# Two row gathers that skip rows against two that fetch every row

## The edit

In `prepare`, `inw` and `off` and the three instructions a chunk that fill them are gone, and `idf` is a plain copy of the source index. Both loops issue the same 880 indirect transfers without a bound, so each fetches all its 128 rows. The clearing of the buffers and POOL's wait for it are gone in both loops. Rows of edges outside the window are multiplied with zero, as before. Nothing else differs.

```diff
@@ prepare
                             then(nc.vector.tensor_scalar(rel[:, c, :], eidx[:, 1, c, :], win_col[:, c:c + 1], None, ALU.subtract))
-                            then(nc.vector.tensor_scalar(inw[:, c, :], rel[:, c, :], 0.0, None, ALU.is_ge))
-                            then(nc.vector.scalar_tensor_tensor(off[:, c, :], rel[:, c, :], float(P), inw[:, c, :],
-                                                                ALU.is_lt, ALU.mult))
-                            then(nc.vector.tensor_scalar(inw[:, c, :], off[:, c, :], -float(OUTSIDE), float(OUTSIDE),
-                                                         ALU.mult, ALU.add))
-                            nc.vector.tensor_tensor(idf[:, c, :], eidx[:, 0, c, :], inw[:, c, :], ALU.add).then_inc(masked, 1)
+                            nc.vector.tensor_copy(idf[:, c, :], eidx[:, 0, c, :]).then_inc(masked, 1)
@@ aggregate, POOL
-                        limit = pool.alloc_register("limit0")
-                        pool.reg_mov(limit, N - 1)
                         for s in range(STEPS):
                             u = s % U
-                            if s < U:
-                                pool.wait_ge(cleared, u + 1)
                             pool.wait_ge(ps_made, s + 1)
                             for g in range(G):
                                 m = s * G + g
                                 pool.indirect_dma_start(rows[:, u, g, :], None, y_d[0:N, :],
-                                                        bass.IndirectOffsetOnAxis(src_t[:, m:m + 1], 0),
-                                                        bounds_check=limit, oob_is_err=False).then_inc(rows_in[u], 16)
+                                                        bass.IndirectOffsetOnAxis(src_t[:, m:m + 1], 0)).then_inc(rows_in[u], 16)
@@ aggregate, DVE
-                        for u in range(U):
-                            nc.vector.memset(rows[:, u, :, :], 0.0).then_inc(cleared, 1)
@@ attend, POOL: the same edit, with kv and kv_d
@@ attend, ACT
-                        for u in range(1, U, 2):
-                            nc.scalar.mul(kv[:, u, :, :].rearrange("p g (a b) -> p (g a) b", b=P),
-                                          ones[:, :].unsqueeze(1).to_broadcast([P, G * 2 * D // P, P]), 0.0).then_inc(cleared_by[1], 1)
                         times(act, at, -2, 1)
@@ attend, DVE
-                        for u in range(0, U, 2):
-                            nc.vector.memset(kv[:, u, :, :], 0.0).then_inc(cleared_by[0], 1)
                         dve.sem_inc(multiplied, 2)
```

More of the change, by code:

```diff
@@ L126, in prepare @@
                 rel = sb(ctx, "rel", [P, TCH, GE])
-                inw = sb(ctx, "inw", [P, TCH, GE])
-                off = sb(ctx, "off", [P, TCH, GE])
                 idf = sb(ctx, "idf", [P, TCH, GE])
@@ L813, in aggregate @@
                 psz = pb(ctx, "psz", [P, 2 * D])
-                cleared, rows_in = sem("cleared"), sems("rows_in", U)
+                rows_in = sems("rows_in", U)
                 hot_made, ps_made, flushed, flushing, zeroed = (
@@ L1039, in attend @@
                 psc = pb(ctx, "psw", [P, 512])
-                cleared_by, rows_in = sems("cleared1_", 2), sems("rows_in1_", U)
+                rows_in = sems("rows_in1_", U)
                 hot_made, turned, copied, expanded, multiplied = (
@@ L1072, in _ @@
                     def _(pool):
-                        limit = pool.alloc_register("limit1")
-                        pool.reg_mov(limit, N - 1)
                         for s in range(STEPS):
                             u = s % U
-                            if s < U:
-                                pool.wait_ge(cleared_by[u % 2], u // 2 + 1)
                             pool.wait_ge(ps_made, s + 1)
```

## The computation

```python
h = relu(layernorm(x))
agg  = segment_sum(h[src], dst)                    # layer 0: add up the rows of the sources
h0   = relu((agg / max(deg, 1)) @ W_l.T + b_l + h @ W_r.T)
x    = x + batchnorm(h0)
h = relu(layernorm(x))
Q, K, V = h @ Wq, h @ Wk, h @ Wv                   # layer 1: 8 heads of 64
score = exp(clip(sum(K[src] * Q[dst]) / 8, -5, 5)) # per edge and head
x = x + batchnorm(h + segment_sum(V[src] * score, dst) / (segment_sum(score, dst) + 1e-6))
```

## Where the time went without the edit

| | |
|---|---|
| median of 3 runs | 3674.06 us (3673.53 to 3675.26) |
| the profiled execution, its own time | 3672.54 us |
| its span in the trace | 3670.7 us |
| PE busy | 2972.1 us (81%) |
| DVE busy | 2502.4 us (68%) |
| POOL busy | 1993.1 us (54%) |
| ACT busy | 1632.5 us (44%) |
| HBM read and written | 750.45 MB, 77.83 MB |

### Profiler output for the unedited kernel

One profiled execution on the slowest core, in us unless ns is written; L12 is line 12 of the kernel. 1 busy time (PEld: TensorE's weight loads), 2 busy tenths in 40 slices (PEclk: granted clock), 3 DMA queues, 4 the chain that ended last, 5 costly groups with the idle time before them and its releaser, 6 DMA issues. The chain is left out here.

```text
span 3670.7 us, 59649 instructions
## 1 busy us (share of the span) xinstructions
PE 2972.1 (81%) x11648; PEld 1502.1 (41%) x11649; DVE 2502.4 (68%) x4615; ACT 1632.5 (44%) x6216; POOL 1993.1 (54%) x1929
## 2 busy tenths in 40 slices
PE   4877676767666775999989999999999999999640
PEld 2432222222222221788864444444444444444210
DVE  4653333333333334555549999999999999999999
ACT  2530000000000001222238999999999999999410
POOL 1017777777777773111116555555555555555456
PEclk9997767777777666999999999999999999999865
DMA  2446666666666663344438888888888888888337
GB/s 79 148 140 174 176 175 175 175 177 180 177 175 175 176 177 118 132 150 150 144 139 301 274 279 274 278 276 276 278 274 276 275 275 277 276 275 276 91 118 216
DMA packets 263476, 750.48 MB, mean 204 GB/s; under 512 B 54179, under 2 KB 54181, under 8 KB 263402
## 3 DMA queue, kind: packets, MB, share of 16 engines
q0 software_dynamic: 197504, 615.66, 52.9%
q1 hardware_dynamic: 58910, 121.60, 10.2%
q10 hardware_dynamic: 7020, 12.80, 0.9%
HBM read 750.45 MB, written 77.83 MB: 226 GB/s over the span
## 5 line engine op out<-in xcount | busy, mean ns | idle before, releaser
L1082 POOL DMA_INDIRECT kv<-kv_d,src_t x880 | 878.5, 998 | 631.2 <-PE psw L1228 460.7
L833 POOL DMA_INDIRECT rows<-y_d,src_t x880 | 894.4, 1016 | 492.9 <-issue 262.2
L1104 ACT ACTIVATE kv<-kv,wgt 128x64 f32<-128x64 f32 x4400 | 1096.9, 334 | 0.0
L1225 PE MATMUL psa<-kv,hot 128*128 128x512 f32 x1760 | 863.1, 613 | 29.3 <-ACT kv L1104 27.9
L923 PE MATMUL pss<-rows,hot 128*128 128x512 f16 x1760 | 624.4, 488 | 296.2 <-DMA rows<-y_d,src_t 243.9
L1134 DVE TENSOR_TENSOR kv<-kv,ps_q 128x1024 f32<-128x1024 f32 x440 | 534.5, 1215 | 31.2 <-PE ps_q L1209 22.6
L1147 DVE TENSOR_REDUCE score<-kv 128x16 f32<-128x1024 f32 x440 | 532.9, 1211 | 0.0
L1021 ACT ACTIVATE var<-var 128x512 f32<-128x512 f32 x2 | 1.3, 629 | 1184.9 <-DVE var L1008 1184.9
L1225 PEld LDWEIGHTS psa<-kv,hot 128*128 128x128 f32 x1760 | 303.4, 189 | 396.3 <-issue 387.3
L1209 PE MATMUL ps_q<-sums,hotT 128*128 x1760 | 453.4, 380 | 0.1
L857 DVE TENSOR_SCALAR rd<-psc 128x1 f32 (+1 forms) x49 | 7.8, 158 | 596.2 <-PE psc L925 596.2
(11 more groups left out here) (191 smaller groups left out, 3569.3 us busy)
## 6 DMA issues: line engine op xcount, KB each, us to landing
kv_d<-o_sb SPq DMA_DIRECT2D x49, 512.0 KB, 2.8
rows<-y_d,src_t POOLq DMA_INDIRECT x880, 3.7
kv<-kv_d,src_t POOLq DMA_INDIRECT x880, 5.3
y_d<-y SPq DMA_DIRECT2D x49, 256.0 KB, 2.0
x_d<-x_sb SPq DMA_DIRECT2D x49, 256.0 KB, 3.3
h_d<-h SPq DMA_DIRECT2D x49, 256.0 KB, 3.4
h1b<-h_d SPq DMA_DIRECT2D x49, 256.0 KB, 2.7
x1b<-x_d SPq DMA_DIRECT2D x49, 256.0 KB, 3.9
```

Of the source, the lines that this page charges most:

```text
L833: pool.indirect_dma_start(rows[:, u, g, :], None, y_d[0:N, :], bass.IndirectOffsetOnAxis(src_t[:, m:m + 1], 0), bounds_check=limit, oob_is ...
L1082: pool.indirect_dma_start(kv[:, u, g, :], None, kv_d[0:N, :], bass.IndirectOffsetOnAxis(src_t[:, m:m + 1], 0), bounds_check=limit, oob_is_ ...
L1104: last = nc.scalar.mul(v, v, wgt[:, u, g * HEADS + h:g * HEADS + h + 1])
L1225: nc.tensor.matmul(pss[:, ds(par, D)], hot[:, u, g, :].bitcast(F32), kv[:, u, g, D:2 * D], start=False, stop=(g == G - 1), skip_group_chec ...
```

## Expected

POOL's issuing was taken to bound the aggregation loop, while the attention loop hides POOL's change. The terms -4.4 - 1.1 - 43.1 + 2 - 6 gave -52.6 us, so 3621.5 us for the median, range 3609 to 3648.

## Timing with the edit

New time over old: 0.9833, so faster.

The changed kernel takes **3612.91 us** in the median (3612.32 to 3613.78, 4 runs), the kernel before 3674.46 (3673.53 to 3675.26, 4 runs): the ratio is 0.9833 (95% interval 0.9816 to 0.985), 61.6 us less. Forecast were 3621.5 (3609 to 3648), 52.6 less. The profiled execution took 3613.78 us with a span of 3611.8, against 3672.54 and 3670.7, so the two traces differ by 58.9 us; the other 2.7 lie in how these two executions stand to their medians.

The account below looks back on a forecast made before the run.

Parts of the forecast that it names:

- Tables: In the table-making chunks, the dropped instructions save time on the path: 4.4 us less over four chunks (4.0 to 4.8).
- Start of the aggregation: Without the clearing, POOL's first transfer starts with the aggregation block: 1.1 us less (0.9 to 1.2).
- POOL's instruction: In the aggregation loop, each of 880 transfers without a bound is 49 ns shorter: 43.1 us less.
- More data in the aggregation: In the aggregation loop, fetching all rows, at 206 GB/s, costs nothing while POOL is the slower.
- End of the aggregation: The last, formerly empty step now fetches rows, mostly node 0, and lands late: 2 us lost (0 to 4.2).
- Start of the attention: Without clearing, the attention loop's one-hots and first multiplication start earlier: 6 us less (2 to 8.1).
- The rows become late next: At the attention's start, fetched rows then limit the first multiplication, which starts 5.1 to 6.9 us earlier.
- Rest of the attention: In the steady attention loop, all rows at 311 GB/s are covered by POOL's lead: no change.
- A: Rival on POOL's transfers: the bound is free, the 50 ns being the 1 KB rows; 3664.6 us, chance 0.14.
- B: Rival in the steady attention loop: it becomes bound by transfers; 3701.5 us at 295 GB/s, chance 0.04.
- C: Rival in the aggregation loop: load of fetched rows stretches POOL's instructions, giving back 16 us; 3637.5 us, chance 0.10.
- main case: The whole-kernel forecast without the rivals: 52.6 us less, 3621.5 us, with 3612 to 3633 if the mechanism holds.

Follow-up runs that it names:

- experiment 4: Changed kernel with all clearing of the row buffers and POOL's waits for it put back, still no bound; 3618.64 us, ratio 0.9848.
- Experiment 5: Changed kernel with each aggregation step's one-hot made twice on VectorE, the first into a tile nobody reads; 3622.09 us, ratio 0.9856.
- experiment 1: Changed kernel with the bound put back on the aggregation loop's 880 transfers alone, every row still fetched; 3662.27 us, ratio 0.9968.
- experiment 3: Kernel before with plain source indices in its tables, bound and clearing kept, so nothing is skipped; 3672.46 us, ratio 0.9994.
- experiment 9: Changed kernel with the padding edges' source indices spread over 352 different nodes instead of all node 0; 3611.82 us, ratio 0.9826.
- experiment 11: Changed kernel with padding indices spread and eight unread multiplications filling PE's idle time at the attention loop's start; 3610.11 us, ratio 0.9826.
- experiments 1 and 2: Changed kernel with the bound put back in one loop, all rows fetched: aggregation alone 3662.27 us, attention alone 3612.32 us (ratio 0.9833).

## Review

### Why the prediction was right, point by point

The mechanism held in each part: POOL's instruction sets the aggregation, the bound costs it time, the skipping saved it none, and the attention loop hides both POOL and the added bytes. The sizes, against the shifts above:

- **Tables**, -4.4: -4.7. From the copy to the next instruction there are 0.21 us, where I had carried over the old instruction's 0.34:

```profile
31.94 0.29 DVE L244 CAST idf<-eidx 128x256 f32<-128x256 int32 x1
32.15 0.35 DVE L243 TENSOR_SCALAR rel<-eidx,win_col 128x256 f32<-128x256 int32 x1
```

- **Start of the aggregation**, -1.1: POOL's first gather comes 0.65 us behind VectorE's first instruction, not at once; against 1.18 before that is -0.5, and experiment 4 gives the same. The other 0.8 of the shift are in `embed`, which the change doesn't touch.
- **POOL's instruction**, -43.1: -50.4 between first and last start. This is the term that was mis-sized most. I had taken the middle between the bound that the 4 KB rows gave (44 ns) and that of its own 2 KB rows (54); it is 52, in both loops, so 880 x 0.052 = 45.8. My reading that the 10 ns between 2 and 4 KB rows apply to the table's 1 KB too, in one direction or the other, was wrong: 1 and 2 KB rows cost the same 946 without a bound. The rest, 4.4 us, is that the mean came nearer to the median (13 ns above it, not 18), for which my sum had no term. Experiment 5 shows what raises the mean above the median; why the changed kernel has less of it (82 stretched transfers, not 108) wasn't tried. Putting the bound back costs 49.4 us (experiment 1).
- **More data in the aggregation**, 0: nothing that is seen (experiment 3), at 206 GB/s and share 0.72.
- **End of the aggregation**, +2: +2.3. The last step waits for rows that were not fetched before, and 0.7 us of it are the one node's row fetched 352 times (experiment 9); I had taken 0.7 for it as well. The 2.6 us that the prediction estimates with the Trainium skill, "DMA: Bandwidth & Descriptors", anatomy of a software DMA, is not what this loop shows: its shortest landing is 3.4.
- **Start of the attention**, -6: right by experiment 4, where the clearing costs 5.1 us in this stage and the whole kernel gets 5.7 slower. The traces of before and after alone give less: -5.4 at the first multiplication, of which 1.8 are gone at the fourth, and -3.9 for the stage counted from the stores of `kv_d`. Most of these 1.8 are no price of the earlier start, since experiment 4, with the clearing, has a late fourth multiplication too; only 0.4 are. The low clock of PE at this place, which accounts for 1.8 us of a 3.27 us wait (experiment 11), is in no term of the prediction. "The rows become late next" was right for the first two steps; behind them it is PE.
- **Rest of the attention**, 0: the last multiplication has the shift of the fourth to 0.1 us.
- After it 1.1 us more went, in stages that the change doesn't touch; I have no cause for it.

Of the rivals, A (the bound is free) is refuted by experiments 1 and 2, B (bound by transfers) does not occur, since 373 GB/s are carried without a wait and about 405 are reached, and C's stretching exists but follows VectorE's work, and it is smaller in the changed kernel than before. The time was within the main case's own range, 3612 to 3633, and at its fast end. In the traces the shift is 6.3 us more than my sum: POOL's instruction gave 7.3 more than its term and the last stages 1.1, while the attention's start gave 2.3 less. That these cancel in part is luck.

### What to carry to other kernels

Where the engine that issues gathers is the bound and transfers have room (share 0.72 here), count instructions and their length, not bytes: an option of the instruction that costs 5% of it costs that 880 times, and what it saves in bytes may be worth nothing. The same saving is worth nothing where another engine is the bound; the waits of the issuing engine tell the two apart beforehand (5.5 us against 460.7). Look also at what runs beside the issuing engine: its instructions were stretched only beside VectorE's work with two SBUF inputs. Pad lists of indices with different rows rather than one. And where a stage starts, read TensorE's granted clock beside the waits for it, before putting them down to the change.

### What the runs showed of the hardware

- A skipped row still left a packet. Before, 54,179 packets were under 512 B, now 35,237: 18,942 less, which is the 12,640 skipped rows of the attention loop and about half of the 12,640 of the aggregation, with the number of all packets unchanged (263,476 and 263,475). Experiment 3, with the bound but nothing skipped, has 35,237 too. So a skipped row was a packet of its own, or half of one; by queue 0's bytes of about 4 bytes a row (an estimate: the 12,640 rows of 6,144 B would be 77.66 MB, and the queue moved 77.56 more). This goes with POOL's instruction being no shorter where rows were skipped; that the one causes the other is argued, not shown.
- POOL's indirect transfers lasted longer than their median only beside a VectorE instruction with two SBUF inputs (82 of 389 that overlapped one in the changed kernel, and 0 of the other 491).
- The gathers with the added stream drew 407 GB/s over 1530 us, with a share of 1.03, and the gathers alone 409 to 415 at the start of the changed loop (four windows of 4 us from 1874 on). The Trainium skill, "DMA: Bandwidth & Descriptors", specifications, gives about 358 GB/s as the limit of HBM for one core; its section "Measured" says that each core gets roughly that when both cores of an HBM domain stream. With one core at work these runs went above it; what two would get no run here shows.
- The cost of a bound was 52 ns in the median for 128 indices, with rows of 2 KB and of 4 KB.
- 352 fetches of one row made the end 0.7 us late.
